# Landmark attention on eight cores: k projected ahead of the scores in chunks 1 to 5, and copied ahead of the first exponential

## The chip, the cores and the metric

One Trainium2 chip, all eight cores, each with its own part of the batch and no traffic between them in the part that is looked at here. The metric is the device time in microseconds of the slowest core, as the median over runs. Each core has TensorE (matmuls; PE in the profile, its weight loads PEld), VectorE (DVE), ScalarE (ACT), GpSimd (POOL) and SyncE (SP, which issues the transfers here). They run side by side, each through its own instructions in order, and wait for each other by semaphores.

## What is computed

Input is x, 32 images of 128 channels and 48 by 48 pixels. A first layer adds a group-normalised, input-dependent 3 by 3 convolution. The second, of which the change is a part, adds an attention with 64 landmarks over the n = 2304 pixels of an image as tokens, 8 heads of 16:

```python
x = x + _L0_conv_ref(_gn(x), ...)
x = x + _L1_conv_ref(_gn(x), ...)

# _L1_conv_ref, b images, n tokens, h = 8 heads, d = 16, m = 64 landmarks
q, k, v = jnp.split(seq @ w_qkv, 3, axis=-1)          # to heads
q = q * d ** (-0.5)
q_land = q.reshape(b, h, m, l, d).mean(axis=3)
k_land = k.reshape(b, h, m, l, d).mean(axis=3)
attn1 = softmax(einsum('bhid,bhjd->bhij', q, k_land))
attn2 = softmax(einsum('bhid,bhjd->bhij', q_land, k_land))
attn3 = softmax(einsum('bhid,bhjd->bhij', q_land, k))
out = attn1 @ moore_penrose_pinv(attn2) @ (attn3 @ v)
res = conv_general_dilated(v, res_kernel, ...)        # 33 taps along the tokens, per head
out = (out + res) @ w_out + b_out
```

## The kernel before

Each core finishes four images (MINE). Three phases follow one another: the convolution layer, the pseudo-inverse of the landmark attention, and `phase_attention`. The last one takes the four images in turn. An image has a first part, 9 steps over pairs of token tiles, for attn3 and attn3 @ v, and a second part, **chunks**: 6 chunks (NCH) of 384 tokens (CW), chunk c = 0 to 5, in which attn1 is formed and used. The chunks of an image that has a follower (images 0 to 2; `follows` is true) carry a second load: k, v and q of the *next* image are projected there, with products for its landmark maxima. The chunks of the last image have none of this (`last_chunks` on TensorE).

No scheduler sets the order. Each engine has a program of its own, written out by hand, and semaphores join them. In a chunk of an image with a follower TensorE does, by lines of the profile:

- scores, `scores1`: L1825, four products on 32 rows each of the array (float, in two passes: 8 matmuls), and L1828, their mask part (bf16), into the PSUM banks 0 to 3. Its waits are for earlier chunks: the second exponential of the chunk before, the maxima of banks 2 and 3, and the output projection and the residual of two chunks before.
- k, L1887, one full-array product into one of the two auxiliary banks 6 and 7, which k, v, q and the first two landmark products use in turn (`aux`).
- v, L1885, three products of 128 columns.
- the residual of the chunk before, transposed into bank 0, L1869 (`turn_residual`). It waits for the first exponential of this chunk, which reads banks 0 and 1.
- the first landmark product, L1899, on the bf16 copy of k; q, again L1887; the second landmark product, L1899; the third and fourth, L1903, into banks 2 and 3. The first waits for the copies of k, q for its bank (v's copy frees it), the second for the bank of the first (VectorE's maximum frees it).
- the output projection of the chunk before, L1877, and then the denominators and numerators of attn1, L1854 and L1859, on 32 columns of the array each.

In chunk 0 the tail of attn3 @ v (L1776) and of its token maxima (L1803) stands between scores and k, and the small products L1834 and L1843 further on.

ScalarE does in a chunk: the first exponential over banks 0 and 1 (L1649), k's two copies (L1674 to float, L1675 to bf16), v's copy (L1671), the second exponential over banks 2 and 3 (L1649), q's two copies (L1674, L1675), and the output of the chunk before (L1689). The copies are `project`, the exponentials `exp1`.

VectorE does: L1568, which adds the transposed residual of the chunk before to Y; the maxima over the first two landmark products (L1534) and over the other two (L1537); the reciprocal of the denominators (L1559) and the product with it (L1562). GpSimd copies the edges of v for the convolution (L1349, L1351) and adds the output to x (L1476).

Tiles that share their place with earlier ones have those names in the profile: XV stands for kT, qT, the normalised input and the v tiles, junk for kTb and qTb, W for weights, K for constants.

Of the kernel before, what the change touches and what calls it, by code (L numbers as in the profile page):

```python
# [46 lines left out]
NCH = N // CW  # L47
# [1307 lines left out]
def phase_attention(nc, g):  # L1355
# [14 lines left out]
    with ExitStack() as ph:  # L1370
# [32 lines left out]
        def turns_due(u):  # L1403

            return [c for c in range(NCH - 1) if (TPC * (c + 1) + 1) // 2 == u]
# [15 lines left out]
        def aux(b, key):  # L1421

            if key in OWN:
                n, base = OWN[key], b * PER
            else:
                n, base = NXT[key], b * PER + len(own) // 2
            return n % 2, base + n // 2
# [3 lines left out]
        def rt_banks(follows):  # L1431

            return (0, 1) if follows else (6, 7)

        def images(eng, image):
            for b in range(MINE):
                image(b, b + 1 < MINE)
# [188 lines left out]
        @block.scalar  # L1626
        def _(act):
            a = nc.scalar

            def norm(n, c):  # L1630

                cols = slice(CW * c, CW * (c + 1))
                a.activation(XN[:, cols], X1[:, n, cols], ACT.Identity, bias=NM2[:, n:n + 1], scale=R2[:, n:n + 1]).then_inc(xn_ready, 1)

            def exp3(b, u):

                act.wait_ge(sim_ready, b * ISSUED + (u + 1))
                if u >= 2:
                    act.wait_ge(av_tiles, b * NB + (u - 1))
                slot = 2 * (u % 2)  # L1640
                a.activation(E3[:, slot:slot + 2, :].rearrange("p t (j c) -> p j t c", j=PAIRS),  # L1641
                             PS[:, 0:PAIRS, 0:2 * S3].rearrange("p j (t c) -> p j t c", t=2), ACT.Exp).then_inc(sim_done, 1)

            def exp1(b, c, g):

                act.wait_ge(sim_ready, b * ISSUED + (NB + c + 1))
                if g == 0 and not (b == 0 and c < 2):
                    act.wait_ge(nd_ready, b * NCH + (c - 1))
                a.activation(E1[:, c % 2, 2 * g:2 * g + 2, :], PS[:, 2 * g:2 * g + 2, 0:CW], ACT.Exp).then_inc(sim_done, 1)  # L1649

            def residual(b, h):

                bank, before = aux(b, ("res", h))
                act.wait_ge(aux_ready[bank], before + 1)
                if h == 0:
                    act.wait_ge(res_turned, b * NCH + NCH)
                a.copy(RES[:, :, DH * h:DH * (h + 1)], PS[:, AUX[bank], 0:NT * DH].rearrange("p (t d) -> p t d", d=DH)).then_inc(aux_free[bank], 1)

            def token_shift(b, c):

                bank, before = aux(b, ("m1t", c))
                act.wait_ge(aux_ready[bank], before + 1)
                a.copy(tok_shift[:, CW * c:CW * (c + 1)], PS[0:M1_N, AUX[bank], 0:CW]).then_inc(aux_free[bank], 1)

            def project(b, what, c):

                bank, before = aux(b, (what, c))
                act.wait_ge(aux_ready[bank], before + 1)
                ps, cols = PS[:, AUX[bank], 0:CW], slice(CW * c, CW * (c + 1))
                if what == "v":  # L1670
                    a.copy(VP4[:, TPC * c:TPC * (c + 1), :, 0:DH], ps.rearrange("p (t h d) -> p t h d", t=TPC, h=NH)).then_inc(aux_free[bank], 1)  # L1671
                    return
                dst, low, scale = (qT, qTb, QSCALE) if what == "q" else (kT, kTb, 1.0)
                a.mul(dst[:, cols], ps, scale)  # L1674
                a.mul(low[:, cols], ps, scale).then_inc(aux_free[bank], 1)  # L1675

            def landmark_shift(b):

                act.wait_ge(m3t_ready, b + 1)
                for p in range(PAIRS):  # L1680
                    last = a.copy(land_shift[ROWS * p:ROWS * p + 1, :], PS[0:1, 2, 128 * p:128 * (p + 1)])
                last.then_inc(m3t_taken, 1)

            def projection_out(b, c, follows=True):

                act.wait_ge(wo_ready, b * NCH + (c + 1))
                if not (b == 0 and c < 2):
                    act.wait_ge(fin, b * NCH + (c - 1))
                a.activation(Z[:, c % 2, :], PS[:, rt_banks(follows)[1], 0:CW], ACT.Identity, bias=bo).then_inc(wo_taken, 1)  # L1689

            def chunks(b, follows):

                for c in range(NCH):
                    exp1(b, c, 0)
                    if follows:
                        project(b, "k", c)
                        project(b, "v", c)
                    exp1(b, c, 1)
                    if c == 0:
                        act.wait_ge(w2_ps, b + 1)  # L1700
                        a.copy(W2[:], PS[:, TURN_BANK, 128:256]).then_inc(w2_ready, 1)
                    if follows:
                        project(b, "q", c)
                    if follows and c >= 1:
                        projection_out(b, c - 1)
                    if not follows and c >= 2:
                        projection_out(b, c - 2, False)
                if follows:
                    for h in range(NH // 2):
                        residual(b, h)  # L1710
                    projection_out(b, NCH - 1)
                    act.wait_ge(qbd_ready, b + 1)
                    landmark_shift(b)
                    for h in range(NH // 2, NH):
                        residual(b, h)
                else:
                    projection_out(b, NCH - 2, False)

            for p in range(PAIRS):
                last = a.copy(IAb[ROWS * p:ROWS * p + 2, :, :], K[0:2, K_IA:K_IA + 2 * LM].rearrange("p (h m) -> p h m", h=2))  # L1720
            last.then_inc(ia_ready, 1)

            def image(b, follows):

                for u in range(NB):
                    exp3(b, u)
                    if 1 <= u < 1 + NCH and follows:
                        norm(b + 1, u - 1)
                    for c in turns_due(u):
                        token_shift(b, c)  # L1730
                token_shift(b, NCH - 1)
                chunks(b, follows)

            images(act, image)

        @block.tensor
        def _(pe):
# [141 lines left out]
            def project(b, what, c):  # L1879

                bank = aux_bank(b, (what, c))
                cols = slice(CW * c, CW * (c + 1))
                if what == "v":
                    for j in range(TPC):
                        last = mm(PS[:, AUX[bank], 128 * j:128 * (j + 1)], XN[:, CW * c + 128 * j:CW * c + 128 * (j + 1)], wv, start=True, stop=True)  # L1885
                else:
                    last = mm(PS[:, AUX[bank], 0:CW], wq if what == "q" else wk, XN[:, cols], start=True, stop=True)  # L1887
                last.then_inc(aux_ready[bank], 1)
# [23 lines left out]
            def chunks(b):  # L1912

                for c in range(NCH):
                    scores1(b, c, True)
                    if c == 0:
                        values3(b, NB - 1)
                        token_shift(b, NCH - 1)
                    pe.wait_ge(xn_ready, b * NCH + (c + 1))
                    project(b, "k", c)  # L1920
                    project(b, "v", c)
                    if c == 0:
                        turn_wt(b)
                    else:
                        turn_residual(b, c - 1, True)
                    landmark_max(b, c, 0)
                    if c == 0:
                        pinv_values(b)
                    project(b, "q", c)
                    landmark_max(b, c, 1)  # L1930
                    landmark_max(b, c, 2)
                    landmark_max(b, c, 3)
                    if c >= 1:
                        project_out(b, c - 1, True)
                    values1(b, c)
                turn_residual(b, NCH - 1, True)
                for h in range(NH // 2):
                    residual(b, h)
                project_out(b, NCH - 1, True)
                landmark_shift(b)  # L1940
                for h in range(NH // 2, NH):
                    residual(b, h)
# [113 lines left out]
```

## Time and profile before

| what | value |
|---|---|
| time, median of 3 runs | 702.06 us (701.8 to 702.19) |
| the profiled execution, its own time | 701.37 us |
| its span, slowest core (7) | 699.6 us |
| spans of the eight cores | 695.7 to 699.6 us |
| TensorE busy | 626.8 us, 90% |
| VectorE busy | 535.0 us, 76% |
| ScalarE busy | 532.0 us, 76% |
| GpSimd busy | 364.3 us, 52% |

The span is from the first to the last instruction of the core; the execution's own time has what lies around it too. The attention phase takes the last 262 us of the span, from 437 us on. Its three stretches of chunks that carry the next image lie at about 457 to 498, 527 to 568 and 597 to 637 us. A timeline row gives the start of a group in us from the span's start and the time from its first start to its last end. Ends of matmuls are modelled and reach into the next group, so what a group takes is read from one start to the next. The brackets give the idle time ahead of a group and what ended it; for PEld "issue" means that it waited for nothing that the profile shows.

### The profile page before, as it was taken

The page shows a single profiled execution, that of the slowest core. Times are in us where ns is not written, and L with a number is a line of the kernel's source. Part 1 is how long each engine was busy: PE and PEld are TensorE (multiplying, and loading weights), DVE is VectorE, ACT ScalarE, POOL GpSimd, SP SyncE. Part 2 cuts the span into 40 slices and gives each one's busy share as a digit, 9 for nine tenths or more (in the row PEclk, how much of TensorE's full clock was granted, in tenths as well). Part 3 has the DMA queues.
Part 4 walks back from the last instruction along what each step waited for, and adds up shares of the span by engine and source line. Part 5 has one row for each costly group of instructions (what it writes and reads, how often), then busy time and mean ns, then how long its engine had stood idle before and what let it go on. Part 6 is the DMA issues. An engine that isn't in the chain of part 4 may idle for free. (4 is left out here: it accounts for less than half of the span.)

```text
span 699.6 us, 18312 instructions; the slowest of 8 cores (695.7 to 699.6 us)
## 1 busy us (share of the span) xinstructions
PE 626.8 (90%) x7052; PEld 355.6 (51%) x7052; DVE 535.0 (76%) x1141; ACT 532.0 (76%) x1189; POOL 364.3 (52%) x341
## 2 busy tenths in 40 slices
PE   0899899889999999999699998999999999999996
PEld 0344444444444444445457887544654455445532
DVE  2698988888889888896595999568556855685567
ACT  3589999999999999998566997856575657565643
POOL 2489888988889888986643542032203220322002
PEclk9999999999999999999899999999999999999999
DMA  8433323362333323300000000000000000001001
GB/s 247 165 137 136 127 84 131 138 182 92 128 138 136 111 98 135 137 1 1 1 1 0 2 1 1 3 2 1 35 36 2 0 37 35 1 1 43 28 3 68
DMA packets 8086, 45.96 MB, mean 66 GB/s; under 512 B 704, under 2 KB 3008, under 8 KB 3520
## 3 DMA queue, kind: packets, MB, share of 16 engines
q1 hardware_dynamic: 8000, 44.79, 18.2%
q8 instruction: 57, 0.93, 0.6%
q14 instruction: 29, 0.24, 0.1%
HBM read 40.07 MB, written 4.72 MB: 64 GB/s over the span
## 5 line engine op out<-in xcount | busy, mean ns | idle before, releaser
L869 PE MATMUL PS<-c_FP,c_Wd 128*64 128x288 f32 x768 | 106.5, 411 | 0.7 <-ACT c_FP L683 0.7
L404 DVE SCALAR_TENSOR_TENSOR X<-PS,c_bias_o,XV 128x576 f32<-128x576 f32 x128 | 98.2, 803 | 2.2 <-PE PS L838 2.2
L276 POOL TENSOR_TENSOR c_hx<-XV 128x1152 f32<-128x1152 f32 x32 | 86.4, 2700 | 2.3 <-DVE c_wcs L443 2.0
L436 DVE TENSOR_REDUCE c_raw<-XV 128x3 f32<-128x768 f32 x96 | 86.9, 930 | 0.0
L1524 DVE TENSOR_REDUCE M<-PS 128x8 bf16<-128x512 f32 x72 | 46.4, 686 | 47.7 <-PE PS L1783 47.7
L856 PE MATMUL PS<-XV,c_wcs 128*32 128x384 f32 (+1 forms) x768 | 78.3, 498 | 1.2 <-ACT c_FP L683 0.5
L283 POOL TENSOR_TENSOR c_sum<-X 128x1152 f32<-128x1152 f32 x31 | 71.0, 2289 | 4.9 <-issue 4.6
L656 ACT ACTIVATE junk<-XV 128x2304 bf16<-128x2304 f32 x32 | 68.9, 2152 | 1.7 <-DMA XV<-in_x 1.4
L869 PEld LDWEIGHTS PS<-c_FP,c_Wd 128*64 128x64 f32 x768 | 51.4, 135 | 34.7 <-ACT c_FP L683 3.4
L683 ACT ACTIVATE c_FP<-PS,c_fb 128x384 f32<-128x384 f32 x96 | 53.7, 609 | 17.5 <-PE PS L856 17.4
L1476 POOL TENSOR_TENSOR X<-X,Z 128x384 f32<-128x384 f32 x23 | 23.0, 1000 | 82.5 <-ACT Z L1689 82.5
L668 ACT ACTIVATE junk<-X 128x2304 bf16<-128x2304 f32 x31 | 65.5, 2114 | 0.0
L1559 DVE RECIPROCAL rec<-PS 128x384 f32<-128x384 f32 x23 | 58.7, 2554 | 8.4 <-PE PS L1854 8.4
L1649 ACT ACTIVATE E<-PS 128x768 f32<-128x768 f32 x48 | 38.9, 823 | 34.2 <-PE PS L1828 34.2
L838 PE MATMUL PS<-c_Y,c_T 32*128 32x288 f32 x512 | 55.5, 447 | 0.0
L289 POOL TENSOR_TENSOR c_sum<-c_sum 128x576 f32<-128x576 f32 x31 | 40.7, 1312 | 25.4 <-DVE c_xl L448 24.8
L1641 ACT ACTIVATE E<-PS 128x1024 f32<-128x1024 f32 x36 | 36.9, 1025 | 14.9 <-PE PS L1762 14.8
L1349 POOL COPY VH<-XV 32x408 f32<-32x408 f32 (+1 forms) x24 | 11.9, 495 | 64.7 <-ACT XV L1671 63.2
L1173 POOL TENSOR_SCALAR V<-Q 128x512 f32<-128x512 f32 x24 | 20.4, 849 | 41.0 <-DVE Q L1215 22.3
L661 ACT ACTIVATE c_junkm<-c_hx 128x1152 bf16<-128x1152 f32 x32 | 38.9, 1214 | 0.7 <-POOL c_hx L276 0.7
L709 ACT ACTIVATE c_ex<-PS,c_nmx 128x64 f32<-128x64 f32 x120 | 35.9, 313 | 1.3 <-DVE c_nmx L474 1.1
L838 PEld LDWEIGHTS PS<-c_Y,c_T 32*128 32x128 f32 x512 | 26.4, 183 | 19.3 <-issue 19.2
(232 smaller groups left out, 1495.7 us busy)
## 6 DMA issues: line engine op xcount, KB each, us to landing
XV<-in_x SPq DMA_DIRECT2D x32, 1152.0 KB, 6.2
out<-X SPq DMA_DIRECT2D x3, 1152.0 KB, 4.2
out<-X SPq DMA_DIRECT2D x1, 768.0 KB, 3.4
c_T<-in_tables SPq DMA_DIRECT2D x1, 609.5 KB, 11.4
TM<-in_skew SPq DMA_DIRECT2D x1, 512.0 KB, 9.1
TNP<-in_skew SPq DMA_DIRECT2D x1, 384.0 KB, 11.6
out<-X SPq DMA_DIRECT2D x2, 192.0 KB, 1.9
K<-in_consts SPq DMA_DIRECT2D x1, 377.0 KB, 8.8
```

The costliest lines, as they stand in the source:

```text
L276: p.tensor_tensor(hx[:], X[:, u % XRING, 0:N // 2], X[:, u % XRING, N // 2:N], ALU.add).then_inc(x_half, 1)
L283: p.tensor_tensor(sum1[:], seg[:, :, 0:SEG // 2], seg[:, :, SEG // 2:SEG], ALU.add)
L404: v.scalar_tensor_tensor(out_rows(X1[:, b % MINE, :], half, par), PS[:, O_BANK + par:O_BANK + par + 3:2, 0:YCOLS].rearrange("p h (i w) -> ...
L436: v.tensor_reduce(raw2[:, n % 2, KK * k:KK * (k + 1)], part, axis=AX.XY, op=ALU.max)
L656: a.activation(junk[:, int(u == 1)], src, ACT.Square, scale=N ** -0.5, accum_out=st[:, u % 2, 2:3])
L668: a.activation(sink, src, ACT.Square, scale=N ** -0.5, accum_out=st[:, b % 2, 3:4]).then_inc(x1_squared, 1)
L683: a.activation(FP[:, per * c:per * (c + 1), 1:WW + 1], PS[:, f_bank(c), F_COLS[c]].rearrange("p (i w) -> p i w", w=WW), ACT.Relu, bias=fb[ ...
L838: last = mm(PS[:, O_BANK + q, 0:YCOLS], wfz[rows, q, :], Y[rows, b % 2, YCOLS * half:YCOLS * (half + 1)], start=True, stop=True)
L856: last = mm(dst[:, WW * (first - per * c):WW * (last_ - per * c)], wcs[:, m % 2, :], rows[:, r0:r0 + 2 * (last_ - first) - 1:2, :], start= ...
L869: last = mm(PS[64 * h:64 * (h + 1), Y_BANK + half, Y_COLS], Wd[:, m % 2, 64 * dx:64 * (dx + 1)], FP[:, i0:i0 + 2 * per - 1:2, dx:dx + WW], ...
L1524: v.tensor_reduce(bass.AP(groups.tensor, groups.offset, [list(groups.ap[0]), [ROWS, PAIRS], [1, 2]]), PS[:, AUX[bank], :].rearrange("p (g ...
L1559: v.reciprocal(rec[:], PS[:, DEN_BANK, 0:CW]).then_inc(den_free, 1)
```

## The change

In chunks 1 to 5 of images with a follower TensorE forms k ahead of the scores instead of behind them, with the wait for the normalised input moved along, and ScalarE makes k's two copies ahead of the first exponential instead of behind it. Chunk 0 keeps its order, and the last image has no k. The work is the same; VectorE, GpSimd and SyncE have the same instructions in the same order.

```diff
@@ ScalarE, chunks(b, follows)
                 for c in range(NCH):
+                    if follows and c >= 1:
+                        project(b, "k", c)
                     exp1(b, c, 0)
+                    if follows and c == 0:
+                        project(b, "k", c)
                     if follows:
-                        project(b, "k", c)
                         project(b, "v", c)
                     exp1(b, c, 1)
@@ TensorE, chunks(b)
                 for c in range(NCH):
+                    if c >= 1:
+                        pe.wait_ge(xn_ready, b * NCH + (c + 1))
+                        project(b, "k", c)
                     scores1(b, c, True)
                     if c == 0:
                         values3(b, NB - 1)
                         token_shift(b, NCH - 1)
-                    pe.wait_ge(xn_ready, b * NCH + (c + 1))
-                    project(b, "k", c)
+                        pe.wait_ge(xn_ready, b * NCH + (c + 1))
+                        project(b, "k", c)
                     project(b, "v", c)
```

TensorE in a middle chunk of the first image, with its waits, before: the end of the previous chunk (L1859), scores (L1825, L1828), k (L1887), v (L1885), the transposes (L1869), the first landmark product (L1899).

```order
L1859 MATMUL PS<-E,W 32x384 x3
L1825 MATMUL PS<-XV,KBD 128x384 [waits b_pair_free1,b_wo_taken,b_pair_free0,aux_free1,b_sim_done,b_y_ready]
L1825 MATMUL PS<-XV,KBD 128x384 x3
L1828 MATMUL PS<-tok_shift,IAb 128x384 x4
L1887 MATMUL PS<-XV,W 128x384 [waits aux_free1,b_xn_ready]
L1885 MATMUL PS<-W,XV 128x128 [waits aux_free0]
L1885 MATMUL PS<-W,XV 128x128 x2
L1869 MATMUL PS<-K,XV 128x128 [waits b_sim_done]
L1869 MATMUL PS<-K,XV 128x128 x2
L1899 MATMUL PS<-junk,QBDb 128x384 [waits aux_free1]
```

The same place after; every line number of TensorE is 3 higher.

```order
L1862 MATMUL PS<-E,W 32x384 x3
L1890 MATMUL PS<-XV,W 128x384 [waits aux_free1,b_xn_ready]
L1828 MATMUL PS<-XV,KBD 128x384 [waits b_pair_free1,b_wo_taken,b_pair_free0,aux_free1,b_sim_done,b_y_ready]
L1828 MATMUL PS<-XV,KBD 128x384 x3
L1831 MATMUL PS<-tok_shift,IAb 128x384 x4
L1888 MATMUL PS<-W,XV 128x128 [waits aux_free0]
L1888 MATMUL PS<-W,XV 128x128 x2
L1872 MATMUL PS<-K,XV 128x128 [waits b_sim_done]
L1872 MATMUL PS<-K,XV 128x128 x2
L1902 MATMUL PS<-junk,QBDb 128x384 [waits aux_free1]
```

k (L1890) now stands between L1862 and scores, and scores, v and the transposes follow it in their old order.

ScalarE in a middle chunk, before: the output of the chunk before the last (L1689), the first exponential, k's copies, v's copy, the second exponential.

```order
L1689 ACTIVATE Z<-PS,W 128x384 [waits b_wo_ready]
L1649 ACTIVATE E1<-PS 128x768 [waits b_nd_ready,b_sim_ready]
L1674 ACTIVATE XV<-PS 128x384 [waits aux_ready1]
L1675 ACTIVATE junk<-PS 128x384
L1671 COPY XV<-PS 128x24x16 [waits aux_ready0]
L1649 ACTIVATE E1<-PS 128x768 [waits b_sim_ready]
```

And after:

```order
L1689 ACTIVATE Z<-PS,W 128x384 [waits b_wo_ready]
L1674 ACTIVATE XV<-PS 128x384 [waits aux_ready1]
L1675 ACTIVATE junk<-PS 128x384
L1649 ACTIVATE E1<-PS 128x768 [waits b_nd_ready,b_sim_ready]
L1671 COPY XV<-PS 128x24x16 [waits aux_ready0]
L1649 ACTIVATE E1<-PS 128x768 [waits b_sim_ready]
```

The two copies of k have changed places with the first exponential; v's copy and the second exponential stand where they stood.

## Rows read from the trace of the kernel before

**Rows 1.** Busy us (instructions) by stretch, one chunk: PE, PEld, DVE, ACT, POOL, clock, DMA.

```profile
541.00:547.71 6.71, 6.65 (x51) 3.20 (x47) 5.62 (x8) 4.22 (x8) 2.04 (x4) 1.00 0.01 2
```

**Rows 2.** Timeline of TensorE, one chunk, from values to the next scores.

```profile
541.01 0.93 PE L1825 MATMUL PS<-XV,KBD 32*128 32x384 f32 x8
541.75 0.34 PE L1828 MATMUL PS<-tok_shift,IAb 2*128 2x384 bf16 x4
542.03 0.91 PE L1887 MATMUL PS<-XV,W 128*128 128x384 f32 x2
542.78 0.83 PE L1885 MATMUL PS<-W,XV 128*128 128x128 f32 x6
543.45 0.49 PE L1869 MATMUL PS<-K,XV 128*128 128x128 f32 x3
543.99 0.32 PE L1899 MATMUL PS<-junk,QBDb 128*128 128x384 bf16 x1
544.27 0.91 PE L1887 MATMUL PS<-XV,W 128*128 128x384 f32 x2
545.05 0.34 PE L1899 MATMUL PS<-junk,QBDb 128*128 128x384 bf16 x1
...
547.71 0.93 PE L1825 MATMUL PS<-XV,KBD 32*128 32x384 f32 x8
```

**Rows 3.** What L1899, then L1887 waited for: us in total, times.

```profile
  ACT junk L1675: 7.7, 21
  DVE pm L1534: 7.4, 15
...
  ACT XV L1671: 3.2, 15
```

**Rows 4.** Timeline of ScalarE, the same chunk.

```profile
542.14 0.81 ACT L1649 ACTIVATE E<-PS 128x768 f32<-128x768 f32 x1 [1.87 <-PE PS L1828]
542.98 0.49 ACT L1674 ACTIVATE XV<-PS 128x384 f32<-128x384 f32 x1
543.37 0.48 ACT L1675 ACTIVATE junk<-PS 128x384 bf16<-128x384 f32 x1
543.74 0.49 ACT L1671 COPY XV<-PS 128x384 f32<-128x384 f32 x1
544.10 0.84 ACT L1649 ACTIVATE E<-PS 128x768 f32<-128x768 f32 x1
```

**Rows 5.** Timeline of VectorE, the same chunk.

```profile
543.97 0.56 DVE L1568 TENSOR_TENSOR Y<-PS,Y 128x384 f32<-128x384 f32 x1 [0.27 <-PE PS L1869]
544.45 0.55 DVE L1534 TENSOR_REDUCE pm<-PS 128x1 f32<-128x384 f32 x1
...
545.90 1.01 DVE L1537 TENSOR_REDUCE pm<-PS 128x1 f32<-128x384 f32 x2
```

**Rows 6.** Timeline of TensorE, L1877 ahead of full-array work, then ahead of L1825.

```profile
502.34 0.81 PE L1877 MATMUL PS<-Y,W 128*128 128x384 f32 x2
502.98 0.60 PE L1909 MATMUL PS<-K,m 128*1 128x128 f32 x4
...
677.53 0.81 PE L1877 MATMUL PS<-Y,W 128*128 128x384 f32 x2
678.27 0.93 PE L1825 MATMUL PS<-XV,KBD 32*128 32x384 f32 x8
```

**Rows 7.** Timeline of TensorE, transposes at the end of chunk 5.

```profile
567.84 0.55 PE L1869 MATMUL PS<-K,XV 128*128 128x128 f32 x3
568.23 0.65 PE L1791 MATMUL PS<-XV,TM 128*128 128x288 f32 x2
```

## The prediction

> **What bounds the kernel now.** The change touches only the chunks of attention of the three images that have a follower. I read the span and granted clock of the cores first (front section: all within a per cent, no core apart), then the busy time by stretch for one chunk. In the 6.71 us of a chunk TensorE counts as busy for 6.65, at a granted clock of 1.00, its upper level of 2.4 GHz; VectorE has 5.62, ScalarE 4.22, GpSimd 2.04 [rows 1]. That makes TensorE look like the bound, but its ends are modelled, so the next view is its timeline [rows 2]. Its starts give what each group really takes: v's six matmuls take 0.67 (542.78 to 543.45), so 0.11 each; the transposes of the residual that follow are three of these, 0.33, and should make room at 543.78, yet the first landmark product (L1899) starts at 543.99. That is 0.21 lost. This product has 384 bf16 columns, 0.16 (half of a float pass of 0.32, see L1877 below), so it is over at 544.15, while q (L1887) starts at 544.27: 0.12, and its first weight load of 0.11, which nothing covers then, is lost as well. The second landmark product starts at 545.05, where q ended at 545.02 (its 0.75 from 544.27): 0.03. TensorE thus waits 0.47 per chunk.
>
> For whom it waits stands in the waits of these lines: the first landmark product for ACT's bf16 copy of k (L1675, 21 times), q for ACT's copy of v (L1671, 15 times), the second landmark product for VectorE's maximum over the first (L1534, 15 times) [rows 3]. 15 is the number of chunks 1 to 5 of three images, exactly the chunks that change. ScalarE's timeline [rows 4] shows it idle for 1.87 before the first exponential, then with exponential, two copies of k, copy of v and the second exponential back to back. VectorE's timeline [rows 5] shows a chain that the change does not speak of: L1568, which adds the transposed residual, starts at 543.97, 0.52 after the first transpose; the first maximum follows at 544.45 and ends at 545.00; the second landmark product, which needs its bank, starts 0.05 later. From the transposes to that product there is a fixed 1.60, and TensorE's own way there (0.33 + 0.16 + 0.75 = 1.24 without waits) is shorter. **So two of the three waits of TensorE lie beside a VectorE chain that hangs on when the transposes are done.** Taking them away gives nothing by itself.
>
> **The change part by part.** One chunk, times as in the rows, from the end of the previous chunk's L1859.
>
> 1. k first on TensorE. k starts where scores started, 541.01. L1859 works on a quarter of the array's columns, scores (L1825) on a quarter of its rows, k on the whole array. Today there are two changes of such a tiling here (L1859 to scores, scores' mask part L1828 to k); afterwards three (to k, to scores, to v). The price of one is in two rows: L1877, a full-array pair like k, takes 0.64 when full-array work follows (502.34 to 502.98) and 0.74 when L1825 follows (677.53 to 678.27) [rows 6]; and k's own pair takes 0.75 after a change (542.03 to 542.78) [rows 2], 0.11 over 0.64, the uncovered weight load. One change is 0.10 + 0.11 = 0.21, say 0.20. k ends and scores start at 541.01 + 0.75 + 0.10 = 541.86; L1828 starts 0.74 later, 542.60 (541.01 to 541.75 today); v starts 0.28 later, 542.88 (541.75 to 542.03 today); it takes 0.67 + 0.11, as its first load is now the uncovered one: 543.66. The transposes could start at 543.66 instead of 543.45. This 0.20 is an addition to the work of TensorE, not a wait.
>
> 2. k's copies first on ScalarE. k's products end at 541.01 + 0.91 = 541.92, the copies start 0.05 later (as L1649 starts at 542.14, 0.05 after L1828's end at 542.09), at 541.97, and with today's steps of 0.39 and 0.37 (542.98, 543.37, 543.74) ScalarE is free at 542.73. They fit in the 1.87 of idle time and cost nothing, as long as scores are not done before 542.73. If ScalarE were held up before k's copies, they would push the exponential by their 0.76.
>
> 3. The first exponential. It starts 0.39 after L1828 (541.75 to 542.14), so at 542.99, and ends 0.81 later, at 543.80; today it ends at 542.95. v's copy starts then at 543.83 to 543.85 against 543.74 today, the second exponential at 544.20 against 544.10. Nothing gained, nothing much lost: ScalarE does the same in front of v's copy.
>
> 4. The transposes wait for the first exponential, since they write into bank 0 that it reads (the wait for b_sim_done on L1869). Today that wait is met 0.50 before it matters (542.95 against 543.45). Now it is not: 543.80 + 0.04 of signalling (v's copy ends 543.74 + 0.49 = 544.23, q starts 544.27) = 543.84. Queued behind the waiting transposes on TensorE are the first landmark product, q and all that follows. And a group held at its first load takes more than 0.33: at the end of a chunk sequence, where nothing can be loaded ahead, the three took 0.39 (567.84 to 568.23) [rows 7]. They are done at 543.84 + 0.39 = 544.23, against 543.78: **0.45 later**, of which 0.20 is the added change of tiling and 0.25 is the wait.
>
> 5. What is late next. The first landmark product no longer waits for k's copy and starts at 544.23 to 544.3; q's bank is free when v's copy ends (543.84 + 0.49 + 0.04 = 544.37), q would be through at 545.12. But VectorE's chain moves with the transposes: L1568 at 544.42, its maximum at 544.90 to 545.45, the second landmark product at 545.05 + 0.45 = 545.50. TensorE waits 0.38 there instead of 0.03. The two waits that the change takes off (0.21 and 0.23) come back as one of 0.18 plus load at the transposes and one of 0.38 at the second landmark product. Everything after that hangs on it: the other two landmark products, output projection, values, and the next chunk's k. The last maxima (L1537) end at 546.91 today, and scores start at 547.71, so with scores 0.85 later in their chunk this wait stays covered, as do ScalarE's projection copy and GpSimd's adds, which move along with it.
>
> Sum: 6.71 + 0.45 = 7.16 us per chunk, 15 times: +6.75 us. Chunk 0 keeps its order, and so does the last image (front, the change). DMA is at about 0 in these stretches. The profiled execution took 701.37: 708.1. The median of the runs lies 0.69 above it, 702.06: **708.8 us**.
>
> By bounds: the price of the change from full array to row tiles may be nothing (lower end, since 0.21 is read from groups with other neighbours), see rival B, +3.7. The upper end is a slower release: the first landmark product started 0.14 after the end of k's copy today (543.37 + 0.48 = 543.85 to 543.99) where q needed 0.04 after v's; the 0.10 more on the transposes makes +0.55 per chunk, +8.2, 710.3. I take 0.04, since the transposes have one wait at their load like q.
>
> The trace has no row in which a row-tiled group follows k. The Trainium skill has two rules on it. "TensorEngine Tiling (Array Packing)", section "Key Properties", says that changing the tiling mode drains TensorE; by that the added change costs, and the sum is the 0.45 above. "TensorE: Matmul & The Clock Gate", section "The mechanism", says that a weight load which goes to the background buffer or to other rows is pulled ahead of matmuls in flight; by that it would be hidden, and the sum is that of rival B. The 0.74 against 0.64 of [rows 6] agrees with the first.
>
> **The rivals.**
> A, faster: the waits go and nothing comes in their place. Then a chunk loses 0.47 and pays 0.20 of tiling change: -0.27, times 15 = -4.0, 698.1. For it: each of the three waits is there, 15 times [rows 3], and two are for ScalarE's copies. Against: it needs the transposes to start at 543.66 although the exponential that they wait for ends at 543.80, and VectorE's 1.60 to shrink. It would decide if L1568 and its maximum did not stand between transposes and second landmark product, that is if 1.60 were under 1.24. Chance 0.04.
> B, slower by less: loads for scores are pulled ahead and no change of tiling is paid. Scores start at 541.76, L1828 at 542.40, exponential 542.79 to 543.60, transposes from 543.64, done at 544.03: +0.25 per chunk, +3.7, 705.8. For it: weight loads do run beside matmuls all over the chunk (PEld busy 3.20 of 6.71) [rows 1]. Against: [rows 6]. Chance 0.10.
> C, no change: as B, and besides the transposes are not held (the exponential ends before v does). Then they are done at 543.78 as today, VectorE's chain stands, and the earlier copy of k only moves TensorE's wait to the second landmark product: 702.1. It would need the exponential 0.2 shorter than its 0.81. Chance 0.03.
> D, slower by more: the upper end above, or k's copies reach into the exponential. Even if the two did not overlap they would end at 541.97 + 0.49 + 0.48 = 542.94, before 542.99. 710.3. Chance 0.08.
> That the change does not do what it says is no case: the order of both engines shows it (front).
>
> **How the numbers follow.** Forecast (707.5 to 709.5) 0.75, B 0.10, D 0.08, A 0.04, C 0.03. Predicted time 708.8. The range takes in B and D: 705.5 to 710.4, which leaves out A and C and the far ends of the others. About 0.2%, 1.4 us, is what a measurement of this kernel can tell from no change. Faster 0.04, within it 0.03, slower 0.93.
>
> **What would show it.** In a chunk of the profile after (all of TensorE's lines are 3 higher there): the time from one group of scores to the next is 7.16 instead of 6.71 (steps 1 to 5 together); from k's start to the start of scores 0.85, not 0.64 or 0.75, and v starts with a load of its own (step 1); k's copies come before the first exponential, which starts at once when scores end and not when the copies end (steps 2, 3); the transposes start 0.96 after v instead of 0.67, with ScalarE's exponential as what ended the wait (step 4); the first landmark product waits no more for k's copy, the second one waits for VectorE's maximum as before, 15 times, and by about 0.38 of TensorE's real time, with L1568 and the maximum at their old distances from the transposes (step 5). The prediction is wrong if the transposes are not held, or if something shorter than VectorE's chain sets the second landmark product.

## The result and the profile after

| | before | after |
|---|---|---|
| time, median of 5 runs each | 702.06 us | 709.01 us (708.39 to 709.77) |
| ratio after to before, 95% interval | | 1.0102 (1.009 to 1.0114) |
| the profiled execution, its own time | 701.37 us | 709.17 us |
| its slowest core, span | core 7, 699.6 us | core 3, 707.3 us |
| span of core 7 | 699.6 us | 705.8 us |
| one middle chunk, core 7 | 6.71 us | 7.16 to 7.17 us |

The changed kernel is slower by about 7 us. Some executions of any of these kernels have one die at a lower granted clock and take up to 745 us: the ratios leave them out, the medians of the experiments do not. Rows of after are from core 7, so that they stand beside those of before; the chunk is as long on cores 0, 1, 3 and 5. All TensorE line numbers are 3 higher.

The timeline of TensorE after, one middle chunk from k's start to the next scores; it answers to [rows 2]:

```profile
543.35 0.91 PE L1890 MATMUL PS<-XV,W 128*128 128x384 f32 x2
544.20 0.93 PE L1828 MATMUL PS<-XV,KBD 32*128 32x384 f32 x8
544.95 0.34 PE L1831 MATMUL PS<-tok_shift,IAb 2*128 2x384 bf16 x4
545.22 0.94 PE L1888 MATMUL PS<-W,XV 128*128 128x128 f32 x6
546.19 0.55 PE L1872 MATMUL PS<-K,XV 128*128 128x128 f32 x3
546.58 0.33 PE L1902 MATMUL PS<-junk,QBDb 128*128 128x384 bf16 x1
546.74 0.90 PE L1890 MATMUL PS<-XV,W 128*128 128x384 f32 x2
547.86 0.34 PE L1902 MATMUL PS<-junk,QBDb 128*128 128x384 bf16 x1 [0.22 <-DVE pm L1534]
...
550.52 0.91 PE L1890 MATMUL PS<-XV,W 128*128 128x384 f32 x2
551.36 0.93 PE L1828 MATMUL PS<-XV,KBD 32*128 32x384 f32 x8
```

Four distances matter. From k to scores it is 0.84 (550.52 to 551.36), where k with an uncovered load took 0.75 ahead of full-array work [rows 2]: one half of the added change of tiling, 0.09. The other half, 0.11, is the first load of v, now uncovered: the weight loads (PEld) of scores, like those of v, start only with their product.

```profile
544.20 0.31 PEld L1828 LDWEIGHTS PS<-XV,KBD 32*128 32x128 f32 x8 [0.55 <-issue]
```

From v to the transposes (L1872) it is 0.97 (545.22 to 546.19), where before it was 0.67. From the transposes to the second landmark product 1.67 (546.19 to 547.86), where it was 1.60. And q, which takes 0.75, is through at 547.49, 0.37 before that product starts.

The timelines of ScalarE and of VectorE after, the same chunk; they answer to [rows 4] and [rows 5]:

```profile
544.30 0.49 ACT L1674 ACTIVATE XV<-PS 128x384 f32<-128x384 f32 x1 [1.69 <-PE PS L1890]
544.69 0.48 ACT L1675 ACTIVATE junk<-PS 128x384 bf16<-128x384 f32 x1
545.33 0.81 ACT L1649 ACTIVATE E<-PS 128x768 f32<-128x768 f32 x1 [0.15 <-PE PS L1831]
546.19 0.48 ACT L1671 COPY XV<-PS 128x384 f32<-128x384 f32 x1
546.57 0.82 ACT L1649 ACTIVATE E<-PS 128x768 f32<-128x768 f32 x1
```

```profile
546.78 0.56 DVE L1568 TENSOR_TENSOR Y<-PS,Y 128x384 f32<-128x384 f32 x1 [0.72 <-PE PS L1872]
547.25 0.55 DVE L1534 TENSOR_REDUCE pm<-PS 128x1 f32<-128x384 f32 x1
```

k's copies now lie in ScalarE's idle time and end 0.15 before the exponential may start; the exponential still starts only when scores end, and it ends at 546.14, 0.05 before the transposes. VectorE's addition follows them by 0.59, its maximum ends at 547.80, and the second landmark product starts 0.06 later.

What the transposes waited for, then what the landmark products of L1902 waited for, by the waits of these lines after (us in total, times; core 3, and core 7 has the same); the second answers to [rows 3]:

```profile
  ACT E L1649: 3.5, 15
```

```profile
  DVE pm L1534: 15.8, 30
  ACT junk L1675: 3.8, 6
```

The exponential is a new releaser of the transposes, 15 times, once per changed chunk. The wait for k's bf16 copy went from 21 times to 6: those 15 are gone. The wait for the maximum counts each second landmark product twice after, once at its weight load (0.83) and once at its matmul (the 0.22 in the row above), so 30 and 15.8 us stand for 15 products; the load alone waits 0.83 instead of 0.48 a chunk. Summed over the three stretches of chunks, from the first scores of an image to the first scores of the next, core 7 lost 2.20, 2.23 and 2.19 us: 6.6 us of the 6.95 between the medians.

### The profile page after: what moved, and what is told of

Read it like the earlier page. It is cut to its first block and busy times, and to the rows that moved or that the text cites. A ratio compares the mean times of both kernels' runs of the same rounds, so it can differ in the third digit from the quotient of the medians.

```text
span 707.3 us, 18312 instructions; the slowest of 8 cores (701.5 to 707.3 us)
## 1 busy us (share of the span) xinstructions
PE 632.6 (89%) x7052; PEld 356.2 (50%) x7052; DVE 535.4 (76%) x1141; ACT 533.4 (75%) x1189; POOL 364.1 (51%) x341
## 5 line engine op out<-in xcount | busy, mean ns | idle before, releaser
L869 PE MATMUL PS<-c_FP,c_Wd 128*64 128x288 f32 x768 | 108.0, 416 | 0.7 <-ACT c_FP L683 0.7
L1674 ACT ACTIVATE XV<-PS 128x384 f32<-128x384 f32 x36 | 17.7, 491 | 32.0 <-PE PS L1890 32.0
```

What stands on the lines that cost most here:

```text
L869: last = mm(PS[64 * h:64 * (h + 1), Y_BANK + half, Y_COLS], Wd[:, m % 2, 64 * dx:64 * (dx + 1)], FP[:, i0:i0 + 2 * per - 1:2, dx:dx + WW], ...
```

## The experiments

Each is told against the kernel before that ran beside it. Chunk lengths are distances between starts of scores in the trace.

**One half of the change alone.** Only TensorE's order:

```diff
 # on the kernel before, TensorE, chunks(b)
                 for c in range(NCH):
+                    if c >= 1:
+                        pe.wait_ge(xn_ready, b * NCH + (c + 1))
+                        project(b, "k", c)
                     scores1(b, c, True)
                     if c == 0:
                         values3(b, NB - 1)
                         token_shift(b, NCH - 1)
-                    pe.wait_ge(xn_ready, b * NCH + (c + 1))
-                    project(b, "k", c)
+                        pe.wait_ge(xn_ready, b * NCH + (c + 1))
+                        project(b, "k", c)
```

> TensorE's order of the change alone: k ahead of scores in chunks 1 to 5, ScalarE as before the change (exponential, then k's copies). My theory (changes of tiling, the hold of the transposes by the first exponential, VectorE's chain behind them), counted from scores' old place 541.01: exponential 542.99 to 543.80, k's copies 543.83 to 544.70, v's copy to 545.08, first landmark product 544.84, q 545.12 to 545.87, second landmark product 545.88 instead of 545.05. So +0.83 per chunk, a chunk of 7.54 us, +12.4 us in 15 chunks: 714.5 us. Rival (only the position of k on TensorE costs, ScalarE's order does nothing): the same as the changed kernel, 709.0. Rival (the two halves are independent and each costs something like half): about 705.5.

Measured 712.99 us, ratio 1.0148 (1.0128 to 1.0168), a chunk of 7.38. Neither rival holds, and mine was 0.16 a chunk too high. ScalarE's timeline in this run shows why:

```profile
545.30 0.81 ACT L1649 ACTIVATE E<-PS 128x768 f32<-128x768 f32 x1 [2.72 <-PE PS L1828]
546.00 0.48 ACT L1674 ACTIVATE XV<-PS 128x384 f32<-128x384 f32 x1
546.38 0.50 ACT L1675 ACTIVATE junk<-PS 128x384 bf16<-128x384 f32 x1
546.75 0.50 ACT L1671 COPY XV<-PS 128x384 f32<-128x384 f32 x1
```

The first copy starts 0.70 after the exponential, not 0.84. In the kernel before, the 0.84 of [rows 4] was k's product, not ScalarE: it ends at 542.94, and the copy started at 542.98. The kernel before with a shortened exponential (before_short_exp, below) shows the same: there the product starts at 541.29, and its copy again 0.95 later, with ScalarE idle ahead of it.

```profile
542.24 0.49 ACT L1675 ACTIVATE XV<-PS 128x384 f32<-128x384 f32 x1 [0.35 <-PE PS L1888]
```

The rest is as expected: the transposes are held by the exponential (0.98 from v), the first landmark product by the copy (0.31).

Only ScalarE's order:

```diff
 # on the kernel before, ScalarE, chunks(b, follows)
                 for c in range(NCH):
+                    if follows and c >= 1:
+                        project(b, "k", c)
                     exp1(b, c, 0)
-                    if follows:
+                    if follows and c == 0:
                         project(b, "k", c)
+                    if follows:
                         project(b, "v", c)
```

> ScalarE's order of the change alone: k's two copies ahead of the first exponential in chunks 1 to 5, TensorE as before the change (scores, then k). My theory: k's product ends at 542.94, so its copies start at 542.99 and the exponential only at 543.75, to 544.56; transposes 544.60 to 544.99, v's copy to 545.08, VectorE's addition 545.18, its first maximum 545.65 to 546.20, second landmark product 546.25 instead of 545.05. +1.20 per chunk, a chunk of 7.91 us, +18 us: 720.1 us. Rival (only TensorE's order matters): 702.1, as before the change. Rival (the transposes are not held by the exponential, only k's and v's copies count): v's copy later by 0.85, +0.85 per chunk, 714.8.

Measured 719.21 us, ratio 1.0232 (1.0214 to 1.0251). The chunk is 7.93, where 7.91 was expected; the time is 1 us under the expected one. TensorE's timeline of this run, v, the transposes and the second landmark product:

```profile
548.48 0.83 PE L1888 MATMUL PS<-W,XV 128*128 128x128 f32 x6
550.31 0.55 PE L1872 MATMUL PS<-K,XV 128*128 128x128 f32 x3 [1.00 <-ACT E L1649]
...
551.97 0.34 PE L1902 MATMUL PS<-junk,QBDb 128*128 128x384 bf16 x1 [0.31 <-DVE pm L1534]
```

The hold of the transposes is 1.83 - 0.67 = 1.16 long here, and the second landmark product follows them by 1.66, the same as in the changed kernel (1.67). So each half costs more alone (0.67 and 1.22 a chunk) than both together (0.46). With TensorE's half in place, ScalarE's half saves; and in both traces the transposes hang on the exponential.

**The two terms of the 0.45.** The first exponential was shortened in the changed kernel and in the kernel before:

```diff
             def exp1(b, c, g):
 ...
+                w = CW // 2 if g == 0 and c >= 1 and b + 1 < MINE and not (b == 0 and c == 1) else CW
-                a.activation(E1[:, c % 2, 2 * g:2 * g + 2, :], PS[:, 2 * g:2 * g + 2, 0:CW], ACT.Exp).then_inc(sim_done, 1)
+                a.activation(E1[:, c % 2, 2 * g:2 * g + 2, 0:w], PS[:, 2 * g:2 * g + 2, 0:w], ACT.Exp).then_inc(sim_done, 1)
```

> The changed kernel with the first exponential of 14 of the 15 chunks over half of its columns (384 elements instead of 768 a partition; the other half of E1 keeps old values, so this part of the computation is left out). By the trace 1024 elements take 1.03 and 768 take 0.81, so this one takes about 0.49. My theory: the exponential now ends at 543.48, before TensorE is through with v at 543.66, so the hold (0.25) goes and only the added change of tiling (0.20 to 0.21) stays: chunk 6.92 us, 705.4 us. Rival (the added tiling change costs nothing, all of the 0.45 is the hold): 702.5. Rival (the hold costs nothing, all is TensorE's): 709.0.

> The kernel before with the same shortened first exponential (half of its columns in 14 of 15 chunks, this part of the computation left out). My theory: nothing hangs on its end there: k's product ends at 542.94, after the exponential in any case, and the transposes follow v. 702.1 us, chunk 6.71. Rival (ScalarE's total work sets the chunk in both kernels): 0.32 less per chunk, 697.6.

Measured: changed kernel with the short exponential 706.54 us, ratio 1.0055 (1.0038 to 1.0072), chunk 6.91; kernel before with it 702.44 us, ratio 0.9999 (0.9989 to 1.0009), chunk 6.71. TensorE of the changed kernel with the short exponential, k to the second landmark product:

```profile
547.18 0.91 PE L1891 MATMUL PS<-XV,W 128*128 128x384 f32 x2
548.02 0.93 PE L1829 MATMUL PS<-XV,KBD 32*128 32x384 f32 x8
548.77 0.34 PE L1832 MATMUL PS<-tok_shift,IAb 2*128 2x384 bf16 x4
549.04 0.94 PE L1889 MATMUL PS<-W,XV 128*128 128x128 f32 x6
549.82 0.49 PE L1873 MATMUL PS<-K,XV 128*128 128x128 f32 x3
550.14 0.33 PE L1903 MATMUL PS<-junk,QBDb 128*128 128x384 bf16 x1
...
551.42 0.34 PE L1903 MATMUL PS<-junk,QBDb 128*128 128x384 bf16 x1
```

Now v to transposes is 0.78, so they are not held, and from them to the second landmark product it is 1.60 again, exactly as in [rows 2]. What is left of the change, 6.91 - 6.71 = 0.20, is the added change of tiling; what went, 7.17 - 6.91 = 0.26, is the hold. And the kernel before did not gain from the same shortening, so it is not ScalarE's work as such that counts. The chunk is the expected one (6.92), the time is 1.1 us over the expected 705.4: by the medians this kernel is 4.2 us slower than the one before, by the three stretches on core 7 it is 3.0, and the interval of the ratio, 2.7 to 5.1 us, holds both.

**VectorE's chain.** If addition and maximum set the chunk, the maximum should be put first:

```diff
 # VectorE, chunks(b)
+                    landmark_max(b, c, (0,))
                     if c >= 1:
                         add_residual(b, c - 1, True)
-                    landmark_max(b, c, (0, 1))
+                    landmark_max(b, c, (1,))
                     landmark_max(b, c, (2, 3))
```

> The changed kernel with VectorE's order turned in the chunks of images with a follower: the maximum over the first landmark product ahead of the addition of the transposed residual, instead of behind it. My theory: the second landmark product then waits for the maximum directly behind the first product. In time from k's start: first product at 3.23, maximum 3.60 to 4.15, second product at 4.20 instead of 4.50, right behind q (ends 4.12). A chunk of 6.87 instead of 7.17, 704.5 us. Rival (the exponential sets the chunk, VectorE's chain only looks like it): 709.0.

> The kernel before with the same turned order on VectorE. My theory: there q ends at 545.02 and the second landmark product starts at 545.05, so at most 0.03 per chunk is to be had: 701.7 to 702.1 us, chunk 6.69. Rival (VectorE's order is worth as much here as in the changed kernel): 697.5.

Measured: on the changed kernel 709.45 us, ratio 1.0099 (1.0082 to 1.0116), chunk 7.12 instead of the expected 6.87; on the kernel before 705.23 us, ratio 1.0036 (1.0024 to 1.0048), chunk 6.88 instead of 6.69. Both expectations missed. By the times alone my theory of the chain would have fallen, so the trace of the first of them decides. TensorE, then VectorE:

```profile
547.50 0.89 PE L1891 MATMUL PS<-XV,W 128*128 128x384 f32 x2
548.32 0.34 PE L1903 MATMUL PS<-junk,QBDb 128*128 128x384 bf16 x1
548.49 0.49 PE L1907 MATMUL PS<-junk,QBDb 128*128 128x384 bf16 x2
548.97 0.91 PE L1881 MATMUL PS<-Y,W 128*128 128x384 f32 x2
549.81 0.85 PE L1858 MATMUL PS<-E,K 128*32 128x384 f32 x8
```

```profile
547.70 0.56 DVE L1534 TENSOR_REDUCE pm<-PS 128x1 f32<-128x384 f32 x1 [0.89 <-PE PS L1903]
548.35 0.56 DVE L1568 TENSOR_TENSOR Y<-PS,Y 128x384 f32<-128x384 f32 x1
```

The second landmark product does come 0.30 earlier: 0.82 after q's start instead of 1.12. But the addition starts 0.65 after the maximum, since `add_residual` begins with a drain, and its Y is ready at 548.91. The output projection (L1881) starts at 548.97; the third and fourth product left TensorE free at 548.82. It is held by 0.15, and its first load is no longer covered (0.84 to the values instead of 0.74). That gives the 0.25 back. On the kernel before with this order the output projection waits for the addition too, 15 times, by 0.10 and the same uncovered load. So VectorE's chain has two ends, the maximum for the landmark product and the addition for the output projection, and I had looked at one. (Chunk 4 of the second image is 0.35 longer still, on cores 0, 1, 3, 5 and 7 of either kernel, with VectorE idle 0.45 before the addition for nothing that the profile shows; its cause stays open.)

The cure follows: the drain stands ahead of the maximum, where VectorE is idle.

```diff
 # VectorE
-            def add_residual(b, c, follows):
-
-                v.drain()
+            def add_residual(b, c, follows, drained=False):
+
+                if not drained:
+                    v.drain()
 ...
 # chunks(b)
+                    if c >= 1:
+                        v.drain()
+                    landmark_max(b, c, (0,))
                     if c >= 1:
-                        add_residual(b, c - 1, True)
-                    landmark_max(b, c, (0, 1))
+                        add_residual(b, c - 1, True, True)
+                    landmark_max(b, c, (1,))
                     landmark_max(b, c, (2, 3))
```

> The changed kernel with VectorE's maximum over the first landmark product ahead of the addition of the residual, as in after_max_first, but with the drain that keeps the addition behind the product with the reciprocal moved ahead of that maximum, where VectorE is idle anyway. In after_max_first the addition started 0.65 after the maximum (drained) and its Y came 0.15 too late for the output projection, whose first weight load of 0.10 was then not covered. Without the drain between them the step should be 0.47, as between addition and maximum in the kernel before. Theory (both branches of VectorE's chain set the changed kernel's chunk: maximum to second landmark product, addition to output projection): second landmark product right behind q, output projection unheld, chunk 6.87 instead of 7.12 and 7.17, about 704.5 us. Rival (something else, the exponential say, sets it): 7.1, 709.

> The kernel before with the same order on VectorE, drain included. Theory: q already ends 0.03 before the second landmark product there, and Y comes at 545.39 for an output projection at 545.53, so chunk 6.69, 701.7 to 702.1 us, no difference that can be measured; before_max_first stood at 6.88 because of the drain alone. Rival (the addition must follow the transposes at once, drain or not): 6.88, 704.7.

Measured: on the changed kernel 705.52 us, ratio 1.0036 (1.0022 to 1.005), chunk 6.93; on the kernel before 701.88 us, ratio 0.9988 (0.9979 to 0.9997), chunk 6.69. VectorE on the changed kernel, and TensorE's output projection and values:

```profile
547.72 0.56 DVE L1534 TENSOR_REDUCE pm<-PS 128x1 f32<-128x384 f32 x1 [0.89 <-PE PS L1906]
548.20 0.55 DVE L1569 TENSOR_TENSOR Y<-PS,Y 128x384 f32<-128x384 f32 x1
```

```profile
548.51 0.49 PE L1910 MATMUL PS<-junk,QBDb 128*128 128x384 bf16 x2
548.84 0.88 PE L1884 MATMUL PS<-Y,W 128*128 128x384 f32 x2
549.64 0.85 PE L1861 MATMUL PS<-E,K 128*32 128x384 f32 x8
```

The step is 0.48 instead of 0.65, Y comes at 548.75, the output projection starts in time; only its first load is still partly uncovered (0.80 to the values), which is the 0.06 between 6.93 and the expected 6.87. A changed order on VectorE alone, with every instruction of TensorE and ScalarE where it was, took 0.24 of the change's 0.46 back. The chain is shown. The same order on the kernel before is 0.12% under it, the lowest time here. Its chunks are 0.01 to 0.02 shorter and chunk 1 is 0.10 shorter, so there is a gain, but one at the edge of what these runs can tell from none.

**k further ahead.** k of the next chunk between the output projection and the values, meant to pay neither of the two costs:

```diff
 # on the changed kernel, TensorE, chunks(b)
                 for c in range(NCH):
-                    if c >= 1:
-                        pe.wait_ge(xn_ready, b * NCH + (c + 1))
-                        project(b, "k", c)
                     scores1(b, c, True)
 ...
                     if c >= 1:
                         project_out(b, c - 1, True)
+                    if c + 1 < NCH:
+                        pe.wait_ge(xn_ready, b * NCH + (c + 2))
+                        project(b, "k", c + 1)
                     values1(b, c)
```

> The changed kernel with k of the next chunk one place further ahead on TensorE: between the output projection and the values of the chunk before (full-array work on its left, so no added change of tiling, and scores stand first in a chunk again, so the exponential is not late). TensorE's sum says: three waits of 0.47 can go and nothing is added, down to 6.3 us a chunk, 695. My theory says that VectorE's chain decides: reciprocal to 543.06, product to 543.75, addition, maximum to 544.79, second landmark product at 544.84 (0.21 earlier than before the change, 0.55 after q's end), and k's 0.64 now lies behind it, in line with the output projection and values. A chunk of 7.13, 708.4 us: no better than the change, though it pays neither of its two costs.

> The same with VectorE's turned order (maximum over the first landmark product ahead of the addition of the residual). My theory: maximum at 543.75 to 544.30, second landmark product at 544.35, just behind q (544.29); output projection at 544.85 and Y ready at 544.83. A chunk of 6.64, 0.07 under the kernel before: 701.0 us, perhaps a hair faster than both kernels. Rival (TensorE's sum alone): 695. Rival (output projection waits for the addition that is now later): 6.8 a chunk, 703.4.

Measured 711.38 us, ratio 1.0134 (1.0115 to 1.0154), chunk 7.18; and with the turned VectorE order (drain not moved yet) 707.34 us, ratio 1.0074 (1.0059 to 1.0088), chunk 6.92. TensorE of the first, v and the transposes, then q to the values; and VectorE's product with the reciprocal and its addition:

```profile
545.33 0.93 PE L1888 MATMUL PS<-W,XV 128*128 128x128 f32 x6
546.31 0.55 PE L1872 MATMUL PS<-K,XV 128*128 128x128 f32 x3
...
546.86 0.90 PE L1890 MATMUL PS<-XV,W 128*128 128x384 f32 x2
548.18 0.34 PE L1902 MATMUL PS<-junk,QBDb 128*128 128x384 bf16 x1 [0.43 <-DVE pm L1534]
548.36 0.49 PE L1906 MATMUL PS<-junk,QBDb 128*128 128x384 bf16 x2
548.68 0.81 PE L1880 MATMUL PS<-Y,W 128*128 128x384 f32 x2
549.33 0.81 PE L1890 MATMUL PS<-XV,W 128*128 128x384 f32 x2
550.07 0.85 PE L1857 MATMUL PS<-E,K 128*32 128x384 f32 x8
```

```profile
546.45 0.56 DVE L1562 TENSOR_TENSOR Y<-PS,rec 128x384 f32<-128x384 f32 x1
547.11 0.56 DVE L1568 TENSOR_TENSOR Y<-PS,Y 128x384 f32<-128x384 f32 x1
```

The chunk is near the expected 7.13, and far from the 6.3 of TensorE's sum. The added change of tiling is gone (0.65 from the output projection to k, 0.74 from k to the values). The hold is not, against what was expected: without k between them, scores and v come so close together that the transposes again start 0.98 after v and wait for the exponential, 15 times. But it costs nothing here, since the addition follows not the transposes (0.80 behind them) but VectorE's own product, by 0.66, the step with a drain. That product waits for the reciprocal, and the reciprocal for the denominators, so VectorE's chain now runs from values to values, and k's 0.65 between the output projection and the values lies on it in full. The time is 3 us above my figure for a reason that I had not looked for: in chunk 0 there is no output projection, so k of chunk 1 waits for q's copies to free its bank.

```profile
533.84 0.49 PE L1906 MATMUL PS<-junk,QBDb 128*128 128x384 bf16 x2
534.89 0.88 PE L1890 MATMUL PS<-XV,W 128*128 128x384 f32 x2 [0.57 <-ACT junk L1675]
```

From chunk 0's scores to chunk 1's it is 9.3 us instead of 7.9, three times. The second expectation missed (6.92 instead of 6.64) by the same drain as the max-first runs: the addition starts 0.65 behind the maximum, the output projection is held by 0.15, and its first load is uncovered. Its own rival, that the output projection waits for the later addition (6.8 a chunk), came nearer.

## Why the prediction was right

The time, 709.01, lies 0.2 us from the predicted 708.8, inside 705.5 to 710.4, and the sign was right. That it is as near as 0.2 us is partly luck, as the item on the sum shows. By its steps:

- *k first, one more change of tiling, 0.20.* k to scores was to be 0.85 and is 0.84. after_short_exp isolates the term: 0.20. By the rule of the Trainium skill, "TensorEngine Tiling (Array Packing)", "Key Properties", a change of tiling mode drains TensorE; the trace agrees, with this 0.20. By the rule of the Trainium skill on which rival B stood ("TensorE: Matmul & The Clock Gate", "The mechanism"), loads for other rows or for the background buffer are pulled ahead of matmuls in flight. It did not show at this place: the first load of scores starts at 544.20, with its product.
- *k's copies cost nothing.* So it was: they end 0.15 before the exponential starts. That nothing is gained on ScalarE also holds, but one reading below it was wrong: I took the 0.84 between exponential and copy in [rows 4] as what the exponential takes of ScalarE. It takes 0.70. In the changed kernel v's copy waits for v's product and not for ScalarE, which hid the error (the copy came where it was expected by luck); it surfaced in pe_only.
- *The hold of the transposes, 0.25.* Transposes 0.96 after v expected, 0.97 measured, released by the exponential 15 times; its removal gave 0.26.
- *VectorE's chain carries it to the second landmark product.* 0.38 of waiting expected, 0.37 measured. after_drain_first shows it by changing VectorE alone. What the prediction did not see is the chain's other end at the output projection. In the changed kernel it is not the later of the two, so the sum stood; for the experiments with the turned order it was what failed.
- *The sum.* 0.45 a chunk expected, 0.46 measured, but chunk 1 was 6.79 long before, and so lost 0.38 only: of it the prediction knew nothing. There the addition followed VectorE's own product by 0.65 (466.70 to 467.35), as in k_after_out, and so came 0.62 after the transposes (466.73) instead of 0.52; in the changed kernel the transposes are late enough to hide this. 6.6 us by the trace against 6.75; the medians are 6.95 apart, and no row here shows where the other 0.3 lies.
- *The rivals.* A (the waits go, 698) failed because neither of its conditions was met: the exponential ends after v, and the way over VectorE is longer than TensorE's own. B (705.8) had [rows 6] against it and fell by the 0.84 after. C and D did not occur; no row shows the slower release of D.

## What to carry to other kernels

A wait that is taken away gives only what the next chain behind it leaves: here two of three waits of TensorE were slack beside a fixed path of transposes, VectorE's addition and maximum, and second landmark product, so removing them could only move them. Before moving a matmul group ahead of another, count two things: whether its neighbours use the array in other tiles than it does, and what is released by the group that is now later, down to the first instruction that waits for it. Look at every reader at the end of the chain that is reordered: the maximum's gain was given back by the addition behind a drain until the drain was moved into idle time. And ask what comes last once that chain is short: behind the transposes stood VectorE's own reciprocal and product, 0.17 from setting the addition in the kernel before (543.15 + 0.65 = 543.80 against 543.97), and in k_after_out they did.

## What the runs showed of the hardware

- On ScalarE an exponential over 768 elements a partition counts 0.81 us, but a copy behind it whose data are ready starts after 0.70 (pe_only, and act_only alike); copies of 384 elements follow each other in 0.37 to 0.39 while each counts 0.48 to 0.50. The longer step of [rows 4], 0.84, was a wait, though no idle time is printed there.
- On VectorE the same pair of instructions is 0.65 apart with a drain between them and 0.47 to 0.48 without.
- A group of three transposes that is held at its first weight load takes 0.38 to 0.39 to the next group (546.19 to 546.58), 0.06 to 0.07 more than in a stream, where it is 0.32 (549.82 to 550.14).
